# Nine sampling units of the last image computed by products with hats, and a sample table of 64-number rows

### What does this kernel compute?

```python
p = offsets + p_n + base                  # where each of 9 taps samples, per pixel
px, py = p[..., :N], p[..., N:]
qf = floor(p)                             # clipped to 0..97, as are px and py
x_off = g_lt * x[qx_lt, qy_lt] + g_rb * x[qx_rb, qy_rb] + g_lb * x[qx_lt, qy_rb] + g_rt * x[qx_rb, qy_lt]
x_off = x_off * m                         # m: a sigmoid mask per pixel and tap
out = conv2d(x_off, conv_w, stride=3)     # 9 taps x 32 channels to 32 channels
```

### What does the change do?

Three things change. The sample table has rows of 64 numbers, ordered so that a gather of 128 numbers takes two rows that follow one another; it is half as large, and only ScalarE copies it (VectorE copied the other half before). The offsets of the first chunk of each image are computed after four of the table's fourteen rounds of transposes. And nine units of image 3, groups 8, 15 and 22 of three units each, aren't gathered: for each tap, TensorE multiplies row hats (0 but at the two rows of a sample) with the padded image, read back from the table into SBUF as four cells of 25 columns, in 3 x 2 float32 products, and VectorE multiplies with column hats and sums over 25 columns. The row hats are made by ScalarE from positions that TensorE transposes. The 81 steps are spread over the points of the last stage.

```diff
-TABLE = TROWS * PADW * J
+NROWS = TROWS + 1
+TABLE = PADW * J * NROWS
...
-TSTORES = ((1, 4, 2, 2), (4, 9, 4, 6), (9, 17, 8, 10), (17, 24, 12, 12), (24, 26, 13, 13), (0, 1, 14, 13))
+NEAR_ROWS = ((0, 9), (9, 17), (17, NROWS))
+NEAR_FOR = [next(n + 1 for n, (_, b) in enumerate(NEAR_ROWS) if max(rows) < b) for rows in TURNS]
+EARLY = 4
+TSTORES = ((1, 9, 4), (9, 17, 8), (17, 25, 12), (25, 27, 13), (0, 1, 14))
...
+LAST = B - 1
+DENSE_GROUPS = (8, 15, 22)
+DENSE = {UNITS * LAST + GUNITS * k + i: GUNITS * d + i for d, k in enumerate(DENSE_GROUPS) for i in range(GUNITS)}
+GATHERED = [uu for uu in range(B * UNITS) if uu not in DENSE]
+ORDINAL = {uu: g for g, uu in enumerate(GATHERED)}
+DUNITS = len(DENSE)
+DSTEPS = DUNITS * NTAP
+CELLS = 4
+CELL = W // CELLS
+FINE = CELL + 1
+KTILES = H // 32
+FINES = ((0, 13), (13, FINE))
+TAPS3 = NTAP // 3
+FAR = 1000.0
...
+def dense_points(due):
+
+    resting = len(due) - REST[1] - (NT + 1) - REST[0]
+    points = [*range(resting, resting + REST[0]), *range(resting + REST[0] + NT + 1, len(due))]
+    steps, done, last = [0] * len(due), 0, -1
+    for k in DENSE_GROUPS:
+        usable = [i for i in points if i > last and due[i - 1] < PARTS * (UNITS * LAST + GUNITS * k + 1)]
+        for m, i in enumerate(usable):
+            steps[i] = done + GUNITS * NTAP * (m + 1) // len(usable)
+        done += GUNITS * NTAP
+        last = usable[-1]
+    for i in range(1, len(due)):
+        steps[i] = max(steps[i], steps[i - 1])
+    held = steps[resting + REST[0] - 1]
+    ahead = [min(n + 2, held if i < resting + REST[0] + NT + 1 else DSTEPS) if n else 0 for i, n in enumerate(steps)]
+    return steps, ahead, held
+
+
+DENSE_AT, FILL_AT, DENSE_HELD = dense_points(DUE)
...
-    tables = [nc.dram_tensor(f"sample_table{p}", [TABLE, 4 * C], F32, kind="Internal").ap() for p in range(B)]
+    tables = [nc.dram_tensor(f"sample_table{p}", [TABLE, 2 * C], F32, kind="Internal").ap() for p in range(B)]
...
-                sp.dma_start(base[:, :, :].rearrange("p u n -> p (u n)"), pix_base).then_inc(base_in, 16)
-                sp.dma_start(cw[:, :, :].rearrange("p t o -> p (t o)"), conv_w).then_inc(taps_in, 16)
                 sp.dma_start(x[C:P, p, HALO - 1, :], x[0:P - C, p, HALO + R - 1, :]).then_inc(halo_in, 16)
                 sp.dma_start(x[0:P - C, p, HALO + R, :], x[C:P, p, HALO, :]).then_inc(halo_in, 16)
-                rows_of = tables[p].rearrange("(s r j) k -> s r (j k)", s=PADW, j=J)
-                for a, b, low, high in TSTORES:
-                    sp.wait_ge(tab_low, len(TURNS) * p + low)
-                    sp.wait_ge(tab_high, (len(TURNS) - 1) * p + high)
-                    sp.dma_start(rows_of[:, a:b, :], tab[:, a:b].rearrange("s r j k -> s r (j k)")).then_inc(tab_stored, 16)
+                sp.dma_start(cw[:, :, :].rearrange("p t o -> p (t o)"), conv_w).then_inc(taps_in, 16)
+                sp.dma_start(base[:, :, :].rearrange("p u n -> p (u n)"), pix_base).then_inc(base_in, 16)
+                rows_of = tables[p].rearrange("(s j r) k -> s j r k", s=PADW, j=J)
+                for a, b, copies in TSTORES:
+                    sp.wait_ge(tab_copied, len(TURNS) * p + copies)
+                    sp.dma_start(rows_of[:, :, a:b, :].rearrange("s j r k -> s j (r k)"),
+                                 tab[:, :, a:b, :].rearrange("s j r k -> s j (r k)")).then_inc(tab_stored, 16)
...
+            def load_cells():
+                sp.wait_ge(tab_stored, 16 * len(TSTORES) * B)
+                pixels = tables[LAST].rearrange("(s j r) k -> j r s k", s=PADW, j=J)
+                for t in range(KTILES):
+                    for a in range(CELLS):
+                        for first, last, j, r in band_rows(t):
+                            sp.dma_start(cells[32 * a + first:32 * a + last, t],
+                                         pixels[j, r:r + last - first, CELL * a + 1:CELL * a + 1 + FINE, 0:C]).then_inc(cells_in, 16)
...
-                for u in range(UNITS):
-                    uu = UNITS * p + u
+                for uu in GATHERED:
+                    if uu // UNITS != p:
+                        continue
+                    g = ORDINAL[uu]
                     chunk, i = UNIT_AT[uu]
-                    if i == 0:
+                    if g == 0 or UNIT_AT[GATHERED[g - 1]][0] != chunk:
                         pool.wait_ge(index_ready, chunk + 1)
-                    wait(pool, reduced, uu - RING + 1)
+                    wait(pool, reduced, g - RING + 1)
                     pool.sem_inc(pool_passed, 1)
                     for n in range(NTAP):
                         at = index[:, chunk % SLOTS2, i, n:n + 1].bitcast(U32)
                         pool.indirect_dma_start(
-                            out=got[:, uu % RING, n, :], out_offset=None, in_=tables[p],
-                            in_offset=bass.IndirectOffsetOnAxis(ap=at, axis=0)).then_inc(gathered[uu % RING], 16)
+                            out=got[:, g % RING, n, :], out_offset=None, in_=tables[p],
+                            in_offset=bass.IndirectOffsetOnAxis(ap=at, axis=0)).then_inc(gathered[g % RING], 16)
...
-                for a in range(1, R, 8):
-                    near_rows(a, a + 8)
-                for i in range(len(TURNS)):
-                    if i == 4:
-                        act.wait_ge(halo_in, 32 * (p + 1))
-                        near_rows(R + 1, R + 3)
-                        near_rows(0, 1)
-                    low(i)
-                for n in range(CHUNKS_UPTO[p], CHUNKS_UPTO[p + 1]):
+                act.wait_ge(halo_in, 32 * (p + 1))
+                for a, b in NEAR_ROWS:
+                    near_rows(a, b)
+                for i in range(EARLY):
+                    copy_rows(i)
+                offsets(CHUNKS_UPTO[p])
+                for i in range(EARLY, len(TURNS)):
+                    if i == 9:
+                        masks(CHUNKS_UPTO[p])
+                    copy_rows(i)
+                for n in range(CHUNKS_UPTO[p] + 1, CHUNKS_UPTO[p + 1]):
...
+            def broaden(n):
+                v, h = n // 3, n % 3
+                if v % GUNITS == 0 and h == 0:
+                    act.wait_ge(dense_ready, v // GUNITS + 1)
+                wait(act, rows_spread, n - 1)
+                act.activation(broad[:, n % 2], cell_rows[:, v, TAPS3 * h:TAPS3 * (h + 1), :].rearrange("p n a -> p (n a)").unsqueeze(2).to_broadcast(
+                    [P, TAPS3 * CELLS, 32]), ACT.Copy).then_inc(rows_broad, 1)
+
+            def row_hats(v):
+                wait(act, dense_filled, NTAP * (v - 1))
+                for h in range(3):
+                    n = 3 * v + h
+                    if n == 0:
+                        broaden(0)
+                    if n + 1 < 3 * DUNITS:
+                        broaden(n + 1)
+                    act.wait_ge(rows_spread, n + 1)
+                    to = [row_hat[:, v % 2, t, TAPS3 * h:TAPS3 * (h + 1), :].rearrange("p n s -> p (n s)") for t in range(KTILES)]
+                    for t in range(KTILES):
+                        ins = act.activation(to[t], spread_ps[n % 2][:, 0:TAPS3 * P], ACT.Abs, bias=trows[:, t:t + 1]).then_inc(hat_begun, 1)
+                    act.wait_ge(hat_begun, KTILES * (n + 1))
+                    act.sem_inc(spread_read, 1)
+                    for t in range(KTILES):
+                        act.activation(to[t], to[t], ACT.Relu, bias=ccols[:, 0:1], scale=-1.0).then_inc(hat_ready, 1)
...
+            act.wait_ge(tab_stored, 16 * len(TSTORES) * B)
+            act.wait_ge(chain, MATH * len(CHUNK_OF))
+            act.wait_ge(dense_consts_in, 32)
+            row_hats(0)
+            transform(0)
+            transform(1)
+            row_hats(1)
+            transform(2)
+            for later in range(2, DUNITS):
+                row_hats(later)
+            transform(3)
...
+                hat = col_hat[:, units].rearrange("p u n f -> p (u n) f")
+                then(dve.tensor_tensor(hat, ccols[:, :].unsqueeze(1).to_broadcast([P, GUNITS * NTAP, FINE]),
+                                       inner[:, :, :].rearrange("p u n -> p (u n)").unsqueeze(2).to_broadcast([P, GUNITS * NTAP, FINE]),
+                                       ALU.subtract))
+                then(dve.scalar_tensor_tensor(out=hat, in0=hat, scalar=-1.0, in1=hat, op0=ALU.mult, op1=ALU.max))
+                then(dve.tensor_scalar(hat, hat, -1.0, 1.0, ALU.mult, ALU.add))
+                then(dve.scalar_tensor_tensor(out=hat, in0=hat, scalar=0.0, in1=mask[:, here, :].rearrange("p u n -> p (u n)").unsqueeze(2).to_broadcast(
+                    [P, GUNITS * NTAP, FINE]), op0=ALU.max, op1=ALU.mult))
...
+            def dense_sum(s):
+                v, n = s // NTAP, s % NTAP
+                dve.wait_ge(dense_filled, s + 1)
+                wait(dve, dense_summed, s)
+                for h, (a, b) in enumerate(FINES):
+                    dve.tensor_tensor(spanned[:, a:b, :], dense_ps[s % 2][h][:, 0:C * (b - a)].rearrange("p (f c) -> p f c", c=C),
```

(175 more changed lines are left out.)

35 lines of the change are left out of this document (19 added, 16 removed).

### What did one profiled run look like?

One profiled execution on the slowest core, in us unless ns is written; L12 is line 12 of the kernel. 1 busy time (PEld: TensorE's weight loads), 2 busy tenths in 40 slices (PEclk: granted clock), 3 DMA queues, 4 the chain that ended last, 5 costly groups with the idle time before them and its releaser, 6 DMA issues.

```text
span 3840.5 us, 53612 instructions
## 1 busy us (share of the span) xinstructions
PE 2297.6 (60%) x19558; PEld 1847.0 (48%) x19558; DVE 2176.9 (57%) x4978; ACT 1086.3 (28%) x2728; POOL 2551.6 (66%) x2634
## 2 busy tenths in 40 slices
PE   6979967777777587667774686677772221111012
PEld 4667745556666355556662465466652111101012
DVE  5754468975556788665556787556556333232332
ACT  5644434433323244232330343233221000000000
POOL 3200047777777777777777777777777777777775
PEclk9999977885767778776667678667676555555555
DMA  6621037633113466231132665221132221111111
GB/s 205 201 55 48 1 118 208 200 105 95 53 54 104 138 192 193 78 98 53 54 92 81 197 186 147 72 79 53 54 121 65 65 65 53 52 53 53 53 53 48
DMA packets 194278, 373.99 MB, mean 97 GB/s; under 512 B 59368, under 2 KB 104680, under 8 KB 192832
## 3 DMA queue, kind: packets, MB, share of 16 engines
q1 hardware_dynamic: 109680, 200.06, 17.1%
q0 software_dynamic: 82944, 170.04, 16.5%
q10 hardware_dynamic: 1392, 0.48, 0.1%
HBM read 265.15 MB, written 104.33 MB: 96 GB/s over the span
## 4 chain that ended last, share of the span: by engine, by line
POOL 40%; issue 14%; PE 6%; DVE 4%; ACT 1%; DMA 1%; POOLq 0%; SPq 0%; DVEq 0%; ACTq 0%
POOL got L627 40%; PE gates L1541 2%; PE bank L1347 1%; DVE mx L1026 1%; PE gates L1531 0%; DVE got L927 0%; PE gates L1533 0%; PE gates L1532 0%; DMA got<-sample_table,index 0%; DVE prod L1201 0%; ACT sig L794 0%; ACT tcell L799 0%; DVE gc L1204 0%; DVE samp L942 0%; PE bank L1458 0%
## 5 line engine op out<-in xcount | busy, mean ns | idle before, releaser
L627 POOL DMA_INDIRECT got<-sample_table,index x2592 | 2497.0, 963 | 1144.2 <-issue 785.3
L1347 PE MATMUL bank<-turned,wout 128*128 128x96 f32 x1728 | 307.8, 354 | 758.6 <-DVE x L952 523.6
L927 DVE TENSOR_TENSOR got<-got,bank 128x864 f32<-128x864 f32 x288 | 302.3, 1050 | 745.2 <-DMA got<-sample_table,index 738.9
L1347 PEld LDWEIGHTS bank<-turned,wout 128*128 128x128 f32 x1728 | 295.0, 266 | 776.1 <-DVE turned L946 698.6
L1541 PE MATMUL gates<-hist,whh 128*128 128x96 f32 x2280 | 457.2, 366 | 182.5 <-DVE hist L1207 181.2
L1541 PEld LDWEIGHTS gates<-hist,whh 128*128 128x128 f32 x2280 | 413.4, 271 | 230.6 <-DVE hist L1207 229.9
L710 ACT ACTIVATE pt<-gates 98x512 f32<-98x512 f32 x528 | 288.7, 594 | 353.4 <-PE gates L1441 333.6
L1026 DVE TENSOR_REDUCE mx<-gates 128x2 f32<-128x392 f32 x576 | 295.6, 553 | 90.1 <-PE gates L1427 88.8
L645 ACT ACTIVATE std<-bank,eps 128x1 f32<-128x1 f32 x16 | 4.2, 262 | 944.6 <-PE bank L1337 944.6
L1201 DVE TENSOR_TENSOR prod<-sig,gc 128x192 f32<-128x192 f32 x288 | 103.2, 358 | 291.1 <-ACT sig L794 290.3
L1427 PE MATMUL gates<-kst,qst 96*128 96x196 bf16 x1152 | 187.9, 281 | 123.6 <-DVE mx L1026 104.9
(11 more groups left out here) (163 smaller groups left out, 4005.7 us busy)
## 6 DMA issues: line engine op xcount, KB each, us to landing
kst<-k_parts SPq DMA_DIRECT2D x96, 441.0 KB
got<-sample_table,index POOLq DMA_INDIRECT x2592
qst<-q_parts SPq DMA_DIRECT2D x96, 288.0 KB
k_parts<-kp SPq DMA_DIRECT2D x24, 882.0 KB
k_parts<-kp SPq DMA_DIRECT2D x24, 588.0 KB
q_parts<-qp SPq DMA_DIRECT2D x24, 576.0 KB
q_parts<-qp SPq DMA_DIRECT2D x24, 384.0 KB
k_parts<-kp SPq DMA_DIRECT2D x24, 294.0 KB
```

The lines of the kernel that those rows point to most:

```text
L627: pool.indirect_dma_start(out=got[:, uu % RING, n, :], out_offset=None, in_=tables[p], in_offset=bass.IndirectOffsetOnAxis(ap=at, axis=0)) ...
L927: dve.tensor_tensor(corners, corners, w[:, :, 0:3].unsqueeze(3).to_broadcast([P, NTAP, 3, C]), ALU.mult).then_inc(weighted, 1)
L1347: mm = pe.matmul(out_ps[n % 2][:, at:at + GN], wout[:, tap, :], turned[:, k % 2, tap, :], start=(tap == 0), stop=(tap == NTAP - 1))
```

### What were the times without the change?

| | before |
|---|---|
| median time of three runs | 3842.36 us |
| lowest, highest | 3839.61, 3846.64 us |
| time of the profiled execution | 3842.36 us |
| its span | 3840.5 us |
| busy: TensorE (PE) / weight load (PEld) | 2297.6 / 1847.0 us |
| busy: VectorE (DVE) | 2176.9 us |
| busy: ScalarE (ACT) | 1086.3 us |
| busy: GpSimd (POOL) | 2551.6 us |
| mean granted TensorE clock | 0.704 of full speed |

### What did the forecast say?

The prediction took the kernel to be bound by GpSimd's gathers: 3842 us, less 101 for removed gathers, less 9 for an earlier start, plus 3 for slower gathers, gives 3735 us, 8 times in 10 between 3717 and 3768.

### Faster or slower?

New time over old: 0.9731, so faster.

The changed kernel takes 3735.73 us (3731.79 to 3740.99, 4 runs), the kernel before 3840.99 us (3831.54 to 3846.64, 4 runs with those beside it). The ratio is 0.9731, with a 95% interval of 0.9718 to 0.9745.

The account below looks back on a forecast made before the run.

Parts of the forecast that it names:

- The main cause: GpSimd's gather stream, image 3: nine units of nine taps removed, 81 gathers at 1.25 us each, 101 us saved.
- The new work was hidden: Last stage: between dense groups, 116 us of steps and some 40 us other TensorE work fit 202 us; VectorE's 160 fit 576.
- the 3 us that were allowed for slower gathers: Last stage: gathers running beside the new dense work were allowed to cost 3 us in total.
- First missed term: Before the first gather: half-size table and earlier offsets bring its start forward, about 9 us less if other engines follow.
- Second missed term: TensorE, last stage: 81 steps of 2,400 columns at nearly the full clock, 4.3 us each, 345 us in all.
- the predicted 40 us of other work: TensorE between two dense groups: some 40 us of convolutions and transposes beside 27 dense steps.
- The rival, TensorE left at 1.2 GHz: Dense stage: 8.5 us steps, 270 us against 202 of gathers per group, time about 3860 us; slower given 0.05.
- a ring of six units: Last stage: slack subtracted from the slow-clock stall of 3 x 70 us; the prediction gave it no size.

### Why was the prediction right, and where some of its terms were not?

**The main cause: 81 gathers fewer in a stream without a gap.** The prediction said that GpSimd issues gathers from the first to the last without waiting for anybody, and that 81 fewer save 81 x 1.25 = 101 us. From the first gather's start to the last one's the trace has 3287.1 us before and 3186.8 us after, 100.3 us less, at the same 1.269 us from one to the next. The 1.25 us of the prediction are those of the last stage, where the 81 gathers were (0.947 us of work and 0.305 of issue). With the gathers dropped and no work put in their place the kernel took 3737.75 us, or 0.9735 of the kernel before (0.9722 to 0.9749), where the full change has 0.9731 (0.9718 to 0.9745). With the new table and order of preparation but every unit gathered it took 3836.84 us beside 3837.18 us before. So the gathers account for all that can be measured.

**The new work was hidden, as predicted.** VectorE had waited 576.3 us for corners in the last stage. The sums of the dense units take 212.6 us, 2.6 us a step where 2 had been predicted, and 275.2 us of that wait are left; without the dense work it is 514.2 us. TensorE, busy for 176 of 980 us there, is now busy for 544 of 880. Leaving all this work out changed neither the time, as far as the runs can tell, nor the 947 ns of a gather, so nothing shows the 3 us that were allowed for slower gathers.

**First missed term: the start, predicted at 9 us, measured at 1.1.** The step that failed is that of the first gather's start: "With half the bytes I expect about 9 us less, if the work of the other engines follows." It didn't follow. The same change put the first chunk's offset products after four rounds of transposes. They hold TensorE for 6.3 us just where the remaining rounds would feed the table's stores, and the issue of those ends at 516.7 us, against 510.7 us before. The index is ready 8 us before the table. Counted from the start of the preparation of image 0 the change gained 2.6 us (up to 3.1 in three other executions with the same preparation); with the offset products moved behind the transposes it gained 5.5 us in the one run made, and then the index was last. Neither order gave 9 us, and no run shows whether another would. In the time such a gain can't be seen, as the runs of the changed kernel spread over 9 us.

**Second missed term: a step on TensorE, predicted at 4.3 us, measured at 5.0.** The step that failed is the price of all 81 steps at nearly the full clock. It was taken from offset products that ran so. A step that follows another or a convolution directly takes 4.1 to 4.2 us, one behind a wait of 5 to 7 us takes 5.7 to 7.3, as the timeline of the changed kernel shows on TensorE:

```profile
3343.38 6.48 PE L1554 MATMUL gates<-cells,row_hat 128*128 128x416 f32 x12 [6.76 <-DVE spanned L1080]
3355.14 5.72 PE L1554 MATMUL gates<-cells,row_hat 128*128 128x416 f32 x12 [5.28 <-DVE spanned L1080]
...
3373.13 8.23 PE L1554 MATMUL gates<-cells,row_hat 128*128 128x416 f32 x24
```

The granted clock of 3160 to 3660 us is 0.86, so part of that time ran at 1.2 GHz and the rest at 2.4. The Trainium skill describes this in "TensorE: Matmul & The Clock Gate", section "HAM oscillation — how this bites in real kernels": where the wait between two bursts of matmuls is long enough, the next burst starts at the lower clock. The trace agrees: a step behind a wait of 0.9 or 1.6 us still takes 4.27 us. The Trainium skill's page "FP8 and Floating Point Precision", section "TensorE Precision Notes", says that a true float32 product makes four passes through the array; by that a step of 2,400 columns would take an estimated 4.0 us at 2.4 GHz. The trace agrees: with the products doubled and TensorE busy for all of 3660 to 3730 us, four doubled steps there take 32.43 us, 4.05 us for each set of 2,400 columns.

The miss cost nothing, because 27 steps of 5.0 us are 135 us, with the predicted 40 us of other work 175, and 202 us of gathers lie between two dense groups.

**The rival, TensorE left at 1.2 GHz and the time at 3860 us, did not come.** Without dense work the clock of the stage is 0.54; with it 0.79, and 0.86 in its busiest 500 us. TensorE's waits shrink when it has more to do, and the clock rises: with every product made twice, TensorE waited 5.6 us in front of them instead of 170.5, was busy for 498.66 of 500 us at 1.00, and even then the kernel took 3784.34 us, below the kernel before. So the limit that the rival named, TensorE behind the gathers, exists. It lies between once and twice this work. But the rival's price was too high. Its own terms, 3735 us and 3 x 70 us less a ring of six units (54 gathers, 68 us), give 3877 us and not 3860. And doubled steps, with 8.1 us near the 8.5 us that it gave a step at 1.2 GHz, added only 48.6 us: the first of the three groups held nothing up, around the second GpSimd stood for 12.4 us, and the third put 35.8 us behind the last gather.

The sum, 3842 - 101 - 9 + 3 = 3735 us, met the 3735.73 us partly by luck: the 9 us were about 8 too many and the 3 us weren't there. With what was measured it is 3842 - 100 - 1 = 3741 us, and the 5 us between are less than either kernel varies from run to run. The profiled pair gives 3840.5 - 100.3 - 1.1 = 3739.1 us of span.

### What carries over to other kernels?

Where one engine issues a stream without a gap to the end, price work that is taken from it at one issue interval each, read in the stage where it is removed, and check the replacement against the idle time of each other engine between its deadlines, at the clock that it will have. Faster preparation ahead of such a stream is worth only what its last input gains: list when each input is ready, here the first gather waited for the table until 520 us, and the index was ready at 512. To learn how much room is left, double the hidden work once; here that added 48.6 us.

### What did the runs show of the hardware?

- The time of a gather was independent of what ran beside it in the last stage: 947 ns with TensorE busy for 168 us and VectorE for 299, and 947 ns with 544 and 520 us.
- TensorE's products of one step, 2,400 columns, took from 4.05 us (never idle) to 7.32 us (behind a wait of 5.1 us), and more work raised its clock: from 3160 to 3660 us it was 0.50 in the kernel before, 0.86 in the changed one and 1.00 with the products doubled.
- A table store held SyncE's queue for 0.86 us (median of 20, 0.79 to 2.07) with rows of 64 numbers in four bands, and for 0.33 us (median of 24, 0.31 to 2.37) with rows of 128 numbers in one flat piece, though it moved about half the bytes. In the kernel before the six stores of the first table were issued within 11.9 us, by 510.7 us; the DMA engines moved 236 to 362 GB/s from 503.8 to 517.5 us, and the first gather, which waited for these data, started at 521.3.
- A sum over the middle of three dimensions, 800 float32 numbers of each partition to 32, took VectorE 1.51 us, more than the product of 864 numbers with its 1.05 us.
